# A graph network's edge passes: the one-hots of the adjacency build made half a block earlier, one comparison at a time

## What was changed

Half 0 of a block is built in the block before, after pick group 3 (`hot_p`) and after pick group 4 (`hot_d`). Half 1 is built in its own block, `hot_p` before the first pick group and `hot_d` after it. The four comparisons of a block are the same as before, now each by itself. The semaphore of the one-hots becomes one per half. The first block's half 0 is built at the end of the pass's first step, and the key array has one more block of room, as one block beyond the last is read.

```diff
--- before.py
+++ after.py
@@ -225,7 +225,7 @@
         zero_b = sbp("zero_b", [P, LO], bf16)
         flags = sbp("flags", [P, 6 * J], bf16)
         keep, nkeep, mfirst, mlast, dhi, dlo = (flags[:, n * J:(n + 1) * J] for n in range(6))
-        item_keys = flags[:, 0:2 * NIT].rearrange("p (b k i) -> p b k i", b=NBI, k=2)
+        item_keys = flags[:, 0:2 * (NIT + BI)].rearrange("p (b k i) -> p b k i", b=NBI + 1, k=2)
         def part(buf, n):
             return buf[:, :, :].rearrange("p a b -> p (a b)")[:, n * J:(n + 1) * J]
         is_r, fwd, bwd = (part(rows2, n) for n in range(3))
@@ -346,7 +346,7 @@
         i_inside, i_counted = sem("i_inside"), sem("i_counted")
         i_chunks, i_w_stored, i_w_in = sem("i_chunks"), sem("i_w_stored"), sem("i_w_in")
         i_raw, i_keyed, i_turned, i_keys = sem("i_raw"), sem("i_keyed"), sem("i_turned"), sem("i_keys")
-        b_hot = sem("b_hot")
+        b_hot = [sem(f"b_hot{k}") for k in range(2)]
         b_filled = sem("b_filled")
         b_left = sem("b_left")
         b_stored = [sem(f"b_stored{h}") for h in range(2)]
@@ -932,7 +932,7 @@
                 b = (p.number - 3) * (NBI // 2) + h
                 k, i0 = f * FILL // SUB, f * FILL % SUB
                 if i0 == 0:
-                    pe.wait_ge(b_hot, t * (2 * BI // SUB) + ((b - 2) * (BI // SUB) + k + 1))
+                    pe.wait_ge(b_hot[k], t * 2 + ((p.number - 3) * (NBI // 2 + 1 - k) + h - 1))
                     turn(False)
                 pe.wait_ge(b_left, t * (2 * BI // FILL) + ((b - 1) * (BI // FILL) + f))
                 turn(False)
@@ -1221,26 +1221,30 @@
                                 rmask[:, c0:c0 + m, :].unsqueeze(3).broadcast_to([P, m, R, F]),
                                 ALU.mult).then_inc(e_by_type, 1)
 
-            def item_hots(p, t, h, k):
+            def item_hot(p, t, h, k, a):
 
                 b = (p.number - 3) * (NBI // 2) + h
-                if b == 0:
+                if k:
+                    dve.wait_ge(b_filled, t * (2 * BI // FILL) + (b - 1) * (BI // FILL))
+                elif isinstance(t, int):
                     dve.wait_ge(i_keys, NK)
-                dve.wait_ge(b_filled, t * (2 * BI // FILL) + ((b - 2) * (BI // FILL) + (k + 1) * (SUB // FILL)))
-                at = bass.ds(t * 2 + ((p.number - 3) * (NBI // 2) + h - 2), 1)
-                for o, a in ((hot_p[k], 0), (hot_d[k], 1)):
-                    n = o.shape[2]
-                    i = V.tensor_tensor(o, upto[:, 0:n].unsqueeze(1).broadcast_to([P, SUB, n]),
-                                        item_keys[:, at, a, k * SUB:(k + 1) * SUB].rearrange("p b i -> p (b i)").unsqueeze(
-                                            2).broadcast_to([P, SUB, n]), ALU.is_equal)
-                i.then_inc(b_hot, 1)
-
-            def pick_block(p, t, h, between=None):
+                else:
+                    dve.wait_ge(b_filled, t * (2 * BI // FILL) + ((b - 1) * (BI // FILL) + SUB // FILL))
+                at = bass.ds(t * 2 + (b - k - 1), 1)
+                o = (hot_p, hot_d)[a][k]
+                n = o.shape[2]
+                i = V.tensor_tensor(o, upto[:, 0:n].unsqueeze(1).broadcast_to([P, SUB, n]),
+                                    item_keys[:, at, a, k * SUB:(k + 1) * SUB].rearrange("p b i -> p (b i)").unsqueeze(
+                                        2).broadcast_to([P, SUB, n]), ALU.is_equal)
+                if a:
+                    i.then_inc(b_hot[k], 1)
+
+            def pick_block(p, t, h, between={}):
 
                 for g in range(p.ng):
                     pick_max(p, t, h, g)
-                    if g == 2 and between:
-                        between()
+                    if g in between:
+                        between[g]()
                     if p.is_typed and g >= 1:
                         spread_types(p, t, h, g - 1)
                 if p.is_typed:
@@ -1304,11 +1308,12 @@
                             extra(t, h, first, final)
                         building = p.builds and not first and not final
                         if building:
-                            item_hots(p, t, h, 0)
+                            item_hot(p, t, h, 1, 0)
                         if more:
                             masks(p, t * 2 + (h + 1))
                             if p.kind != "matvec":
-                                pick_block(p, nt, nh, (lambda: item_hots(p, t, h, 1)) if building else None)
+                                pick_block(p, nt, nh, {0: lambda: item_hot(p, t, h, 1, 1), 3: lambda: item_hot(p, t, h, 0, 0),
+                                                       4: lambda: item_hot(p, t, h, 0, 1)} if building else {})
                         m = msg[h]
                         if not (first and h == 0):
                             dve.wait_ge(e_scanned, t * 2 + (p.blocks + h))
@@ -1361,6 +1366,9 @@
                         i.then_inc(e_scanned, 1)
                         if p.number == 3 and first and h == 1:
                             key_items()
+                        if p.builds and first and h == 1:
+                            item_hot(p, 0, 1, 0, 0)
+                            item_hot(p, 0, 1, 0, 1)
                 chained_steps(NI, body)
                 dve.wait_ge(e_scanned, p.blocks + NB)
```

## The computation

```python
def rgcn_conv(x, src, dst, edge_type, W, root, bias):
    x_src = x[src]
    msg = sum over r of where(edge_type == r, x_src @ W[r], 0)
    cnt = zeros((num_nodes, NUM_RELATIONS)).at[dst, edge_type].add(1.0)
    norm = 1.0 / maximum(cnt[dst, edge_type], 1.0)
    return segment_sum(msg * norm[:, None], dst) + x @ root + bias

h = relu(rgcn_conv(x, ..., W1, root1, b1))
x = layernorm(x + log_softmax(rgcn_conv(h, ..., W2, root2, b2)))

def gcn_layer(h, W, b):                       # three times, widths 64, 64, 16
    h = h @ W
    return segment_sum(norm[:, None] * h[row], col) + b
```

## Where the time went without the edit

| | |
|---|---|
| time, median of 3 | 4437.59 us (4425.74 to 4439.22) |
| profiled execution's own time | 4434.66 us |
| its span | 4432.9 us, mean granted clock 0.852 |
| PE, PEld, DVE, POOL, ACT busy | 76%, 67%, 66%, 57%, 16% |
| first and last comparison of the build | 2381.7 us and 3798.7 us |

### Profiler output for the unedited kernel

One profiled execution on the slowest core, in us unless ns is written; L12 is line 12 of the kernel. 1 busy time (PEld: TensorE's weight loads), 2 busy tenths in 40 slices (PEclk: granted clock), 3 DMA queues, 4 the chain that ended last, 5 costly groups with the idle time before them and its releaser, 6 DMA issues.

```text
span 4432.9 us, 92238 instructions
## 1 busy us (share of the span) xinstructions
PE 3374.6 (76%) x33723; PEld 2963.6 (67%) x33723; DVE 2940.5 (66%) x4359; ACT 703.5 (16%) x1305; POOL 2536.6 (57%) x2285
## 2 busy tenths in 40 slices
PE   5878877588888578888656777776777778486987
PEld 4777777577777467777545777775777777443554
DVE  5777777698989879899945666663566666332222
ACT  1222222000000000000012333331233333100000
POOL 3888887577777667777636555555655555500000
PEclk9888888599999789999858898886888988797978
DMA  2344343132333133333212222221222222484637
GB/s 82 113 116 118 107 122 102 30 76 75 76 76 76 27 76 78 75 76 76 51 35 62 77 85 79 81 77 33 80 77 77 84 78 75 157 333 175 231 138 299
DMA packets 223334, 438.90 MB, mean 99 GB/s; under 512 B 77434, under 2 KB 156990, under 8 KB 223240
## 3 DMA queue, kind: packets, MB, share of 16 engines
q1 hardware_dynamic: 127813, 413.58, 27.1%
q0 software_dynamic: 73152, 21.24, 5.3%
q10 hardware_dynamic: 22275, 2.77, 0.4%
HBM read 302.34 MB, written 134.90 MB: 99 GB/s over the span
## 4 chain that ended last, share of the span: by engine, by line
PE 37%; DVE 23%; issue 17%; POOL 13%; DMA 7%; DVEq 2%; SPq 1%; ACT 1%; POOLq 0%; ACTq 0%
PE ps L925 17%; POOL rows L658 9%; DVE tmp L1233 6%; PE ps L1108 5%; DVE msg L1258 3%; PE ps L980 3%; POOL ends L683 3%; DVE msg L1265 3%; DMA runs<-folded 3%; DVE hot_src L1568 2%; PE ps L940 2%; PE ps L919 2%; PE ps L970 2%; PE ps L862 2%; DMA rows<-table,slot 1%
## 5 line engine op out<-in xcount | busy, mean ns | idle before, releaser
L658 POOL DMA_INDIRECT rows<-tableR,slot x1156 | 1414.0, 1223 | 856.5 <-DVE slot L1193 375.8
L925 PE MATMUL ps<-x,hot_src 125*128 125x128 bf16 (+1 forms) x17748 | 1547.1, 245 | 0.0
L925 PEld LDWEIGHTS ps<-x,hot_src 125*128 125x128 fp8e4 x17748 | 1397.5, 107 | 6.2
L658 POOL DMA_INDIRECT rows<-table,slot x952 | 913.3, 959 | 378.0 <-issue 293.7
L1209 DVE TENSOR_REDUCE rows<-ps 128x32 f32<-128x288 f32 (+1 forms) x816 | 421.6, 517 | 688.3 <-PE ps L925 676.0
L996 PE MATMUL ps<-wn,attr 97*128 97x256 bf16 x4896 | 633.1, 282 | 177.3 <-DVE prod L1258 157.6
L919 PE MATMUL ps<-away,code 128*128 128x144 bf16 x1972 | 497.5, 252 | 229.4 <-DVE hot_src L1568 125.4
L996 PEld LDWEIGHTS ps<-wn,attr 97*128 97x128 bf16 x4896 | 476.2, 101 | 281.9 <-issue 212.0
L1233 DVE TENSOR_TENSOR tmp<-prod,flags 128x1536 bf16<-128x1536 bf16 x240 | 404.9, 1729 | 13.7 <-ACT flags L761 13.7
L919 PEld LDWEIGHTS ps<-away,code 128*128 128x128 fp8e4 x1972 | 222.5, 113 | 258.7 <-issue 245.7
L1108 PE MATMUL ps<-wide,xs 125*48 125x480 bf16 (+2 forms) x1500 | 329.1, 380 | 83.6 <-DVEq L1731 74.2
(11 more groups left out here) (299 smaller groups left out, 3470.3 us busy)
## 6 DMA issues: line engine op xcount, KB each, us to landing
wide<-adj SPq DMA_DIRECT2D x45, 3000.0 KB, 16.3
hot_src<-hots SPq DMA_DIRECT2D x68, 624.0 KB
attr<-hiddens SPq DMA_DIRECT2D x68, 576.0 KB
sums<-flat SPq DMA_DIRECT2D x170, 192.0 KB, 1.9
hot_src<-hots SPq DMA_DIRECT2D x68, 480.0 KB
hots<-hot_src SPq DMA_DIRECT2D x34, 768.0 KB, 3.8
adj<-attr SPq DMA_DIRECT2D x30, 750.0 KB, 3.3
adj<-ends SPq DMA_DIRECT2D x30, 750.0 KB, 3.2
```

The source lines that it names most:

```text
L658: pool.indirect_dma_start(out=rows[h][:, c, 0:p.width], out_offset=None, in_=p.table[:, :], in_offset=bass.IndirectOffsetOnAxis(ap=slot[h] ...
L925: i = nc.tensor.matmul(o[:, c, :, q0:q0 + qn], hot_src[h][0:PN, at:at + P], x3[:, d, j, :, q0:q0 + qn], start=False, stop=(j == 2 and d == ...
```

## Timing with the edit

New time over old: 0.9501, so faster.

The changed kernel takes 4212.26 us, the median of 4 runs (4205.83 to 4220.76); the kernel before takes 4435.76 us beside it. The ratio is 0.9501, 95% interval 0.9478 to 0.9524. The profiled execution took 4205.83 us, its span 4203.8 us.

A forecast was written before the change was run, and what follows sets the result against it. TensorE was taken to bound the block, 4.3 us waiting and 16.9 us busy. 60 x (21.5 - 17.2) = 258 us less, minus some 6 us: 4437.6 - 252 = 4185 us, range 4130 to 4280 us.

The forecast's parts named there:

- The wait for the one-hots, 4.3 us a block, would vanish: In the 60 building blocks, both of TensorE's waits for DVE's one-hots should vanish: 60 x 4.3 = 259 us.
- The clock, perhaps 1 us a block: TensorE's clock, down after the 3.35 us wait, may stay up without it: perhaps 1 us a block, 60 us.
- a few short new waits: Short waits between engines in a building block, allowed for in the estimated 17.2 us without a size of their own.
- GpSimd's floor of 15.4 us a block: GpSimd without its 6.1 us wait for the slots needs 15.4 us a building block, a next limit.
- The forecast of 17.2 us a block: Building block after the change, estimated between GpSimd's 15.4 and TensorE's present 16.9 us with a few short waits; before, 21.5 us.
- The lower end of the range, 4130 us: Fastest whole time in the range, described as GpSimd's floor with the clock up.
- The way to the slower side: Comparisons between pick groups free PSUM late; TensorE waits 2.2 us twice a block, 0.3 us more: 4455 us; slower 0.03.
- The four comparisons ahead of the loops, 6 us: Comparisons ahead of the loops, exposed once per pass, take some 6 us off the gain.

## Afterwards

### Why the prediction was right, and where it was mis-sized

The prediction said 4185 us (4130 to 4280), faster with 0.94; measured 4212.26 us, ratio 0.9501 (0.9478 to 0.9524).

**Main cause.** The change takes away the waits of TensorE for the one-hots that stood on the block's path: 4.3 us of a 21.5 us block in the profile before, none in the one after, and the block fell to 17.7 us. The wait for the first half is the main part. With only that half built ahead the kernel took 4199.12 us, as fast as with the whole change (4212.26 us); with only the other half built early it took 4363.97 us, 1.5% less than before instead of 5%. The second half's lead is not worthless beside the first's, it is hidden: in the first blocks of pass 3, where GpSimd does not bound yet, a block took 14.4 and 15.3 us in turn with both halves early and 16.1 and 16.8 us without the second.

**The wait for the one-hots, 4.3 us a block, would vanish: right.** It vanished. But it did not come off whole: 1.9 us a block came back as a new wait of TensorE for ScalarE (38.5 us in 20.1 blocks). In the timeline that wait goes back to rows gathered late, for which DVE and behind it ScalarE stood.

**The clock, perhaps 1 us a block: right in direction and about in size.** Before, nine pick matmuls took 1.28 us after a wait of 3.35 us and 0.76 us later in the block, at a granted clock of 0.50 and of 1.00, the engine's two levels of 1.2 and 2.4 GHz. The granted clock of the stretch (2500 to 2860 us) rose from 0.88 to 0.93 and TensorE's busy time per block fell by 1.2 us (16.86 to 15.65 us). With the first half's wait left in, the clock stayed at 0.87 and the matmuls behind the wait were at 1.28 us again. The Trainium skill, "TensorE: Matmul & The Clock Gate", Part 1, says that the clock gate follows how busy TensorE has been recently; by that rule, the trace agrees. The sum per block: minus 4.3, minus 1.2, plus 1.9 us is minus 3.6 us, and the block went from 21.5 to 17.9 us in that stretch. The forecast took off the 4.3 us alone: it left the clock's gain out of its sum, against a few short new waits that it did not price. Measured, these two came to 1.2 and 1.9 us.

**GpSimd's floor of 15.4 us a block: the step that was mis-sized.** The prediction took the block before and subtracted GpSimd's idle time, which leaves the gathers at their mean of before. They did not stay so: the mean rose from 1127 to 1331 ns, 11 of them with the gaps need 18.0 us, and that is the block. GpSimd became the bound, not TensorE. The forecast of 17.2 us a block against a mean of 17.7 us is 0.5 us x 60 = 30 us, the 27 us between 4185 and 4212 us. That the two lie so close is in part luck: 17.2 us was reasoned from TensorE's work (16.9 us and short waits), and the bound that really stood there, GpSimd's, happened to come out near it; where the gathers were not lengthened the block took 14.8 us. Two of the prediction's numbers don't follow from its own terms. The lower end of the range, 4130 us, was called GpSimd's floor, but 15.4 us a block gives 4078 us, and 4130 us stands for 16.3 us. The way to the slower side, waits of 2.2 us twice a block and 0.3 us more in place of 4.3 us, gives 4462 us and not 4455 us. Nothing measured hangs on either.

**Why the gathers grew.** A gather takes 0.94 us by itself, and one issued while DVE compares ends only 0.8 us after the comparison does: two such took 2.24 and 2.25 us. Before, GpSimd idled 6 us of each block and this was hidden: the ramp in PSUM, which took the stall away (mean gather 961 instead of 1127 ns), left the time of the kernel before unchanged (ratio 1.0009, 0.9993 to 1.0026). After the change the block is short enough for it to bound. With the ramp that the comparisons read moved to PSUM, so that they have one input in SBUF instead of two, and the picks in three PSUM banks instead of four, the gathers fell to 963 ns beside comparisons of the same 1.7 us, and the changed kernel to 4028.99 us. The stall costs the changed kernel 183 us, where the change brought 223 us. The ramp's place and the number of banks were changed together.

**What the splitting did.** The change also put each comparison by itself between pick groups. The prediction gave this no price except in its way to the other side, that late picks would make TensorE wait for PSUM banks; that wait did not appear. It costs time by another route: with the comparisons in pairs again and the lead kept, the kernel took 4140.66 us, ratio 0.9348 (0.9324 to 0.9372). Two single comparisons lengthened the gathers by 2.6 us in the timeline, a pair by 1.75 us; the mean gather was 1245 ns with pairs and 1331 ns with single ones. So 118 of the 204 ns of growth are there with pairs too, and the rest came with the splitting. Its share is not clean: the pairs also stood a pick group earlier in part, and with a pair for the second half after the third pick group and single ones for the first half the mean was 1331 ns as well. Which counts more, the pieces or their places, is open.

**The four comparisons ahead of the loops, 6 us:** four more comparisons are in the trace after (244 against 240). What they cost by themselves was not tested.

### What to carry to other kernels

When a wait on the path is taken away, the next engine's floor is not its busy time of before: work that then overlaps can lengthen it, so look for the instructions whose duration varies (here gathers of 0.94 us and of above 2 us) and ask what ran beside the long ones. Building operands ahead of TensorE pays twice where the wait is long enough for the clock to fall behind it. Cutting a long instruction in pieces is worth a test of its own: here TensorE did not wait for the one-hots with pairs either, and the kernel with pairs was the faster one, 4140.66 against 4212.26 us.

### What the runs showed of the hardware

- An indirect gather issued on GpSimd takes 0.94 us alone. When it starts inside a DVE comparison of two SBUF tensors (1.73 us, bf16, 128x1536) it ends 0.81 to 0.83 us after the comparison: of the 106 gathers that start inside one in 2400 to 2860 us of the changed kernel 104 do, and the other two, which start within 0.03 us of the comparison's start, take 0.94 us. With one of the two inputs in PSUM all 142 that start inside a comparison in the same stretch take 0.94 or 0.95 us, and the comparison is as long as before.
- The scan of DVE, with two inputs in SBUF as well, does the same: in twelve cases of that stretch a gather that starts 0.5 to 0.7 us before its end takes 1.28 to 1.45 us and ends 0.75 or 0.76 us after it.
- The Trainium skill, "SBUF — State Buffer", section "Who interferes with whom", says that a DVE instruction with two SBUF inputs contends with a GpSimd instruction that reads SBUF; by that rule, the trace agrees, as the kernel keeps the gather's indices (`slot`) in SBUF. The same section infers that such an instruction does not stall the descriptor generation of a DMA; here the gathers, whose spans on GpSimd are that issue, do stall, and the measurement decides.
- In the timelines the gathers lose 1.75 us to two comparisons back to back and 2.6 us to two apart. A gather that began at 2572.78 us, inside the first of a pair, ended at 2575.09 us, before the second did at 2575.89 us: it got through near the seam. With the first comparison at the 1.73 us of a single one, it ended some 0.8 us behind that one (an estimate). Why it got through there was not settled.
- TensorE's matmuls kept 0.76 us for nine behind a wait of 1.42 us and took 1.28 us behind waits of 3.4 us and 4.2 us. The granted clock was 0.50 right behind the wait of 3.35 us and 1.00 some 12 us later.
